# Graph layer pair, residual and layer norm on one core: written-out programs, gathers straight into two SBUF areas, rows normalised and scattered in place

## The edit

All five engine programs are Python loops with constant addresses and wait values. Source rows go into a ring of 4, target rows straight into YE, and aggregates straight into AGB, 49 slots of 4 x 96 words a partition; tiles that only stage A needs share the last slots of AGB. The index copies, the copy of targets (YE<-XD) and the round trip over agg_src are gone. Target transposes run one slot after the sources; one chunk moves from B1 to stage A. C2, YN, CE and OUTR are gone: rows are finished in Y (a ring of 4), AGB and YE. In B2 two banks alternate for each of sources, message and products, and the order of TensorE and VectorE is new.

```diff
-            def slot_a(g):
-                ...
-                pool.tensor_copy(idx_s[:, g.par, :], srci[:, bass.ds(g.n * Q, Q)]).then_inc(idx_copied, 1)
-                pool.tensor_copy(idx_d[:, g.par, :], dsti[:, bass.ds(g.n * Q, Q)]).then_inc(idx_copied, 1)
-                pool.wait_ge(idx_copied, g.n * 2 + 2)
-                ...
-                gather(XD, xrows, idx_d, g.par, NP - 1, xd_in)
-                ...
-                gather(XG, xrows, idx_s, g.par, NP - 1, xg_in)
+            sources(0)
+            sources(1)
+            for g in range(G):
+                targets(g)
+                if g + 2 < G:
+                    sources(g + 2)
...
+                gather(ag(g), table1, aggi, g, EP, ag_in[g % 4])
```

SyncE in B1:

```diff
-                if g.within(G - 1):
-                    load_dense(c.shift(1))
-                if g.within(G):
-                    sp.wait_ge(xg_in[c.par], (c.turn + 1) * 16 * Q)
-                    sp.dma_start(agg_src[...], XG[...]).then_inc(agg_out[c.par], 16)
-                if g.shift(-2).within(G):
-                    store_dense(c.shift(-2), True)
+                if c + 1 < C:
+                    load_dense(c + 1)
+                if 0 <= c - 2 < C:
+                    store_dense(c - 2)
```

TensorE in B2 (products and message hold the matmuls of before):

```diff
-            def slot_b2(s):
-                r = s.shift(-1)
-                if s.within(G):
-                    ...
-                    turn_group(XG, s.par, p_src, src_turned)
-                if r.within(G):
-                    ...                      # products of r
-                if s.within(G):
-                    ...                      # message of s
+            front(0)
+            message(0)
+            for g in range(G):
+                if g + 1 < G:
+                    front(g + 1)
+                    message(g + 1)
+                products(g)
```

VectorE in B2:

```diff
-                add root to sources of s; sum_e(t); leaky of s; stats_e_of(t); mean_var_e_of(t)
-                leaky_e(r); scan(e); copy_rows_to(t); rstd_e_of(t)        # r = s - 1, t = s - 2
+                if 0 <= g < G:
+                    add_root(g)              # both passes: the sum, then the leaky one (xs_ready)
+                if 0 <= g - 2 < G:
+                    rstd_e_of(g - 2)
+                if 0 <= g < G:
+                    scan(g + G, msg_banks[g % 2])
+                if 0 <= g - 1 < G:
+                    leaky_e(g - 1)           # waits for c2e_act of g - 1
+                    sum_e(g - 1)
+                    stats_e_of(g - 1)
+                    mean_var_e_of(g - 1)
```

More of the change, by code:

```diff
@@ L34 @@
 BK = EP // P
+NA = G + 1
+NB = C - NA
+XR = 4
+YR = 4
 FLT_MAX = 3.4028234663852886e38
@@ L37 @@
 EPS = 1e-5
-assert C == 2 * G and G % 2 == 1 and HN == GE and EP > E and NP < 1 << 17
+assert HN == GE and EP > E and NP < 1 << 17 and NB < G
 ALU = mybir.AluOpType
@@ L44 @@
 I32 = mybir.dt.int32
[L47 to L67, removed]
 def build(nc, xrows, xcols, ea_t, src_q, dst_q, dst_next_q, src_flat, dst_b, dst_prev_b, dst_shift_b,
@@ L77, in sem, with sems @@
             return ctx.enter_context(nc.semaphore(name))
-        def sem2(name):
-            return [sem(name + "0"), sem(name + "1")]
+        def sems(name, n):
+            return [sem(f"{name}{i}") for i in range(n)]
         table1 = nc.dram_tensor("table1", [EP + 1, D], F32).ap()
@@ L86, in build, with early, ye, ag @@
         z1_dst = nc.dram_tensor("z1_dst", [G, D, GE], F32).ap()
-        agg_src = nc.dram_tensor("agg_src", [G, P, Q * D], F32).ap()
+        AGB = sb("AGB", [P, G * Q * D])
+        YE = sb("YE", [P, G * Q, D])
+        SLOT = Q * D
+        FREE = 26
+        def early(slot, shape, dt=F32, at=0):
+            n = 1
+            for k in shape:
+                n *= k
+            words = n // 2 if dt == BF16 else n
+            ap = AGB[:, slot * SLOT + at:slot * SLOT + at + words]
+            if dt != F32:
+                ap = ap.bitcast(dt)
+            if len(shape) == 2:
+                ap = ap.rearrange("p (a b) -> p a b", a=shape[0])
+            elif len(shape) == 3:
+                ap = ap.rearrange("p (a b c) -> p a b c", a=shape[0], b=shape[1])
+            return ap
+        XG = early(G - XR, [XR, Q, D])
+        ROW = early(G - XR - 2, [2, Q, D])
+        XDT = early(G - XR - 5, [2, GE])
+        junk_v = early(G - XR - 8, [2, BK])
+        junk_a = early(G - XR - 8, [2, BK], at=2 * BK)
+        SB = early(G - XR - 11, [2, GE], I32)
+        GEQ = early(G - XR - 13, [2, GE], BF16)
+        dstn, dstb, dstp, dsts, edge_i, lane_i, turn_i = (early(27, [G * Q], I32, at=i * G * Q) for i in range(7))
+        steps = early(27, [BK + 1], at=7 * G * Q)
+        runs = early(27, [BK], at=7 * G * Q + BK + 1)
+        zrow = early(FREE, [D])[0:1, :]
+        w12 = early(FREE, [D], at=D)
+        w1b_t = early(FREE, [D + 1], at=2 * D)[0:D, :]
+        def ye(g):
+            return YE[:, g * Q:(g + 1) * Q, :]
+        def ag(g):
+            return AGB[:, g * SLOT:(g + 1) * SLOT].rearrange("p (q f) -> p q f", q=Q)
         wm = [sb("wm1", [P, D]), sb("wm2", [P, D])]
@@ L266, in build @@
[L266 to L273, removed]
-        block = ctx.enter_context(nc.Block())
[L277 to L285, removed]
+        weights_in, index_in, buckets_in = sem("weights_in"), sem("index_in"), sem("buckets_in")
@@ new lines, in load_dense, with load_marks, load_attributes @@
+                sp.dma_start(XT[0:D, c % 2, :], xcols[:, c * CN:(c + 1) * CN]).then_inc(xt_in[c % 2], 16)
+            def load_marks(e):
+                g = e % G
+                if e > 1:
+                    sp.wait_ge(scanned, e - 1)
+                sp.dma_start(RUN[:, e % 2, :], same_run[g * GE:(g + 1) * GE].partition_broadcast(D)).then_inc(run_in[e % 2], 16)
+            def load_attributes(e):
+                g = e % G
+                if e > 1:
+                    sp.wait_ge(msg_mm, e - 1)
+                sp.dma_start(XS[D:P, e % 2, :], ea_t[:, g * GE:(g + 1) * GE]).then_inc(ea_in[e % 2], 16)
@@ L424, in _ @@
-            run_slots(sp, slot_b2, 1, 0)
-            for par in (0, 1):
-                sp.wait_ge(y_out[par], 16 * G)
+                if g > 1:
+                    sp.wait_ge(geq_ready, g - 1)
+                sp.dma_start(SB[:, g % 2, :], src_flat[g * GE:(g + 1) * GE].partition_broadcast(P)).then_inc(srcs_in[g % 2], 16)
+            load_dense(0)
+            for s in range(NA + 1):
+                if s < G:
+                    load_marks(s)
+                    load_attributes(s)
+                    load_sources(s)
+                if 0 <= s - 3:
+                    store_dense(s - 3)
+                if 0 <= s - 1 < G:
+                    store_root(s - 1)
+                    store_rows(s - 1)
+                if 0 <= s - 2 < G:
+                    store_z1(s - 2)
+                if s + 1 <= NA:
+                    load_dense(s + 1)
@@ new lines, in load_root, with load_z1, load_group @@
+            def load_root(g):
+                if g > 1:
+                    sp.wait_ge(agg_sum, g - 1)
+                sp.dma_start(RT[:, g % 2, :], root_src[g, :, :]).then_inc(root_in[g % 2], 16)
+            def load_z1(g):
+                if g > 1:
+                    sp.wait_ge(c2e_mm, g - 1)
+                sp.dma_start(HD[0:D, g % 2, :], z1_dst[g, :, :]).then_inc(hd_in[g % 2], 16)
+            def load_group(g):
+                load_root(g)
+                load_attributes(g + G)
+                load_z1(g)
+                load_marks(g + G)
@@ new lines, in _ @@
+            for t in range(NB + G):
+                c, g = NA + t, t - NB
+                if c + 1 < C:
+                    load_dense(c + 1)
+                if 0 <= c - 2 < C:
+                    store_dense(c - 2)
+                if t == 1:
+                    for par, turns in ((0, G // 2 + 1), (1, G // 2)):
+                        sp.wait_ge(root_out[par], 16 * turns)
+                        sp.wait_ge(hd_out[par], 16 * turns)
+                    load_group(0)
+                    load_group(1)
+                if g >= 0 and g + 2 < G:
+                    load_group(g + 2)
@@ L428, in _ @@
+            for i in range(YR):
+                sp.wait_ge(y_out[i], 16 * len(range(i, C, YR)))
         @block.gpsimd
         def _(pool):
-            pool.memset(zrow[:], 0.0).then_inc(const_set, 1)
+            pool.memset(zrow, 0.0).then_inc(const_set, 1)
             pool.memset(epsc[:], EPS).then_inc(ident_set, 1)
@@ L462, in _, with sources @@
-            run_slots(pool, slot_a, 1, 0)
+                        out=to[:, q, :], out_offset=None, in_=rows,
+                        in_offset=bass.IndirectOffsetOnAxis(ap=idx[:, g * Q + q:g * Q + q + 1], axis=0),
+                        bounds_check=bound, oob_is_err=False).then_inc(done, 16)
+            def sources(g):
+                if g >= XR:
+                    pool.wait_ge(xg_in[g % XR], g // XR * 16 * Q)
+                    pool.wait_ge(src_turned, g - XR + 1)
```

(282 more changed lines are left out.)

742 lines of the change are left out of this document (187 added, 555 removed).

## The program it belongs to

```python
# x (100000, 96), src and dst (25000,) with dst sorted, edge_attr_32 (25000, 32), all float32
def conv(x, src, dst, edge_attr, W_msg, W_edge, W_root, b):
    msg = x[src] @ W_msg + edge_attr @ W_edge
    agg = jax.ops.segment_max(msg, dst, num_segments=x.shape[0])
    agg = jnp.where(jnp.isneginf(agg), 0.0, agg)
    return agg + x @ W_root + b

c1 = leaky_relu(conv(x,  src, dst, edge_attr, W1_msg, W1_edge, W1_root, b1))
c2 = leaky_relu(conv(c1, src, dst, edge_attr, W2_msg, W2_edge, W2_root, b2))
out = layernorm(x + c2, axis=-1)                 # mean and variance over 96, eps 1e-5
```

## The kernel as it stood

| what | value |
|---|---|
| time, median of 3 | 1270.53 us |
| the profiled execution: its own time, its span | 1271.98 us, 1270.1 us |
| busy: PE, DVE, ACT, POOL | 989.0, 960.2, 797.2, 829.0 us |
| granted TensorE clock, mean | 0.905 |
| DMA: moved, mean rate | 230.52 MB, 181 GB/s |
| first gather of the aggregates (chain that ended last) | 605.43 us |
| first read of agg_src (the same) | 969.63 us |

### One profiled run, no edit

One profiled execution on the slowest core, in us unless ns is written; L12 is line 12 of the kernel. 1 busy time (PEld: TensorE's weight loads), 2 busy tenths in 40 slices (PEclk: granted clock), 3 DMA queues, 4 the chain that ended last, 5 costly groups with the idle time before them and its releaser, 6 DMA issues.

```text
span 1270.1 us, 28709 instructions
## 1 busy us (share of the span) xinstructions
PE 989.0 (78%) x5883; PEld 689.6 (54%) x5883; DVE 960.2 (76%) x3864; ACT 797.2 (63%) x2114; POOL 829.0 (65%) x939
## 2 busy tenths in 40 slices
PE   3888789788788888897688878787786777777772
PEld 2545555555455555554465656565554666665661
DVE  5868868778778788687576767677766888898893
ACT  2868768777678778687375656566554455554552
POOL 6777767777677767771655555565651577776775
PEclk9988878988888888798898889899997999999996
DMA  4767767877777777675677878787886555665660
GB/s 120 225 191 216 227 190 213 238 204 210 219 199 210 221 209 222 198 217 165 103 178 158 172 148 159 149 155 172 155 151 185 165 173 183 184 188 177 186 194 28
DMA packets 124775, 230.52 MB, mean 181 GB/s; under 512 B 26727, under 2 KB 53294, under 8 KB 124757
## 3 DMA queue, kind: packets, MB, share of 16 engines
q1 hardware_dynamic: 99668, 193.61, 47.9%
q0 software_dynamic: 25088, 36.72, 21.2%
HBM read 135.65 MB, written 86.80 MB: 175 GB/s over the span
## 4 chain that ended last, share of the span: by engine, by line
DMA 19%; issue 13%; DVE 8%; PE 5%; POOL 4%; DVEq 1%; ACT 1%; POOLq 1%; SPq 0%; ACTq 0%
DMA XG<-table,idx_s 11%; DMA agg_src<-XG 6%; POOL XG L440 4%; DVE SC L917 2%; DMA out_rows<-OUTR,idx_o 2%; PE p_row L649 2%; DVE STE L1049 1%; PE p_row L651 1%; PE p_row L650 1%; DVE YE L1041 1%; DVE CE L1036 1%; DVE MVE L1056 1%; ACT CE L802 1%; DMA XG<-agg_src 0%; POOL out_rows L491 0%
## 5 line engine op out<-in xcount | busy, mean ns | idle before, releaser
L440 POOL DMA_INDIRECT XG<-table,idx_s x196 | 198.3, 1012 | 149.0 <-DMA agg_src<-XG 80.0
L491 POOL DMA_INDIRECT out_rows<-OUTR,idx_o x196 | 199.6, 1018 | 99.8 <-issue 87.3
L708 ACT ACTIVATE YN<-Y,NM,RS 128x96 f32<-128x96 f32 x686 | 260.9, 460 | 6.0 <-DVE NM L897 3.5
L440 POOL DMA_INDIRECT XD<-in_xrows,idx_d x196 | 198.6, 1013 | 95.8 <-issue 50.4
L517 PE MATMUL p_h<-XT,wr 128*96 128x512 f32 x294 | 187.9, 726 | 77.7 <-DMA XT<-in_xcols 77.6
L440 POOL DMA_INDIRECT XG<-in_xrows,idx_s x196 | 200.0, 1020 | 59.7 <-issue 57.3
L855 DVE SCALAR_TENSOR_TENSOR H<-H 96x512 f32<-96x512 f32 x147 | 100.1, 681 | 101.8 <-ACT H L754 92.8
L870 DVE TENSOR_TENSOR Y<-p_x,C 128x384 f32<-128x384 f32 x147 | 80.7, 549 | 123.5 <-PE p_x L527 123.5
L553 PE MATMUL p_src<-ident,XG 128*96 128x128 f32 x392 | 69.6, 307 | 96.3 <-DMA XG<-in_xrows,idx_s 89.7
L879 DVE BATCH_NORM_STATS2 ST<-Y 128x6 f32<-128x96 f32 x784 | 143.1, 243 | 0.4 <-DVE Y L870 0.3
L649 PE MATMUL p_row<-wr,HDR 128*128 128x96 f32 x392 | 80.2, 287 | 58.4 <-DVE SC L917 58.4
(11 more groups left out here) (129 smaller groups left out, 2427.6 us busy)
## 6 DMA issues: line engine op xcount, KB each, us to landing
XT<-in_xcols SPq DMA_DIRECT2D x98, 384.0 KB
out_rows<-YN SPq DMA_DIRECT2D x98, 384.0 KB
RUN<-same_run SPq DMA_DIRECT2D x98, 192.0 KB
SB<-in_src_flat SPq DMA_DIRECT2D x49, 256.0 KB
YE<-XD SPq DMA_DIRECT2D x49, 192.0 KB, 2.7
root_src<-RT SPq DMA_DIRECT2D x49, 192.0 KB
table<-ROW SPq DMA_DIRECT2D x49, 192.0 KB
z_dst<-HD SPq DMA_DIRECT2D x49, 192.0 KB, 2.8
```

The costliest lines, as they stand in the source:

```text
L440: pool.indirect_dma_start(out=to[:, par, q, :], out_offset=None, in_=rows, in_offset=bass.IndirectOffsetOnAxis(ap=idx[:, par, q:q + 1], ax ...
L491: pool.indirect_dma_start(out=out, out_offset=bass.IndirectOffsetOnAxis(ap=idx_o[:, g.par, q:q + 1], axis=0), in_=OUTR[:, g.par, q, :], in ...
L708: last = act.activation(YN[:, c.par, r, :], Y[:, c.par, r, :], ACT.Identity, bias=NM[:, c.par, r:r + 1], scale=RS[:, c.par, r:r + 1])
```

## Expected

The prediction took GpSimd to bound stage A, TensorE B1 and a closed loop across engines B2: 1270 - 55 - 60 + 170 = 1325 us, taken as 1305 for some overlap and a less crowded B1, range 1245 to 1350.

## On the chip

New time over old: 1.1811, so slower.

The changed kernel takes 1501.75 us (median of 4 runs, 1498.16 to 1506.0) against 1270.78 us before in the same comparison: 1.1811 times as long, 95% interval 1.1778 to 1.1844. The profiled execution has a span of 1499.1 us; the mean granted TensorE clock falls from 0.905 to 0.839. DMA moves less (202.88 MB instead of 230.52) and slower (135 GB/s in the mean).

The account below looks back on a forecast made before the run.

Parts of the forecast that it names:

- Stage A, 55 us less: Stage A, paced by GpSimd: a slot falls from 11.7 to 10.6 us, the stage about 55 us shorter despite one chunk more.
- B1, 60 us less: Dense chunks in B1: without the round trip a slot falls from 7.4 to 6.3 us for 48 chunks, about 60 us less.
- B2, 170 us more: Second layer's groups in B2: the new order closes a loop, 9 us a group instead of 5.5, some 170 us more.
- an overlap in VectorE's passes and a less crowded B1: VectorE's passes in the B2 loop overlap somewhat and B1 is less crowded, taking the sum from 1325 to 1305 us.
- The way to be faster: B1 falls to 5.5 us and the B2 loop closes in 8.2 us, giving 1235 us; chance of faster 0.20.

## Review

### Why the prediction was right about the side and wrong about the size

The forecast was 1305 us, between 1245 and 1350, and slower with a chance of 0.76; measured were 1501.75. The main cause of the loss is the new order in B2: TensorE does the message of group g+1 ahead of the products of g, and VectorE reaches add_root of g+1 (the sources' rows, which the message multiplies) only behind the tail of g-1 (leaky, sum and statistics of its rows), so the engines work one after the other, 10.1 us a group instead of 5.5. Putting the products back ahead of the message, and nothing else, took the kernel from 1501.75 to 1309.45 us. The second cause is the gathers of the aggregates in B1, which crowd out the loads of XT, the input of the dense chunks; giving the sources without an incoming edge different rows to read took it to 1328.13 us. That kernel leaves out the zero that these sources should read, so its values are not the reference's; it shows the cause and is no cure. The different rows together with a B2 in which VectorE does add_root of g+1 right after the scan of g, and TensorE transposes the sources two groups ahead, gave 1124.68 us, 377 us less than the kernel after.

- **Stage A, 55 us less: right.** It ended 52.6 us earlier. GpSimd set the pace at 10.7 us a slot, 10.6 were said.
- **B1, 60 us less: wrong, and this is the step that failed.** It said that without the round trip over DRAM (each gathered group copied out before its buffer could be used again) TensorE's 5.8 us a chunk would bound the stage. The stage took 63.5 us more: 124 us of the 177 between the sum of the terms, 1325, and the measured time. That the round trip set the pace before is borne out: from 600 to 970 us the chain that ended last in the kernel before is 38.2% landings of gathers and 20.1% copies to DRAM. What was left out, put at nothing without a reason, is what the gathers themselves do to the DMA engines. 79.8% of the sources have no incoming edge and read the same zero row. A packet of these gathers lasted 0.57 us against 0.11 us for gathers of random rows, by each queue's packets and share of time. In the kernel before, which read the same row, a packet lasted 0.38 us and such packets held 40.6% of the DMA engines between 600 and 800 us; its two buffers and the wait for each group's copy to DRAM, seen as pure cost, also kept the number in flight low. With the wait gone and up to four groups in flight they held 76.8%, a load of XT took 20 to 26 us, and TensorE ran a chunk in 15 us. With one group in flight instead of four the kernel took 1331.49 us, with the row still shared; with four allowed and different rows 1328.13 us. So it takes both. In 200 us of the crowded stretch the engines served 4285 gather packets and 3507 others, 1.2 to one, and the others lasted 0.14 us each, no longer than the 0.15 us in the kernel with different rows: the loads lost their time waiting behind slow packets, not on their own way. The Trainium skill ("DMA: Bandwidth & Descriptors", section "Queues, rings and completion order") says that a DMA engine goes round the queues that have work, packet by packet; the two counts fit that, though no run shows the order of the packets.
- **B2, 170 us more: the mechanism right, the size too small.** The prediction named a loop of message, products, ScalarE's copy, VectorE's tail and add_root, 9 us in series, and the chain shows it link by link; but it took 10.1 us, and the stage grew by 218.1 us. The term that was off is TensorE's. Message and products were taken at 1.0 and 2.8 us, from a stretch with a granted clock of 1.00. In the loop TensorE stands still while ScalarE and VectorE work, and the granted clock was 0.72, so part of the matmuls ran at 1.2 GHz instead of 2.4 (a message 2.02 us in one turn, 1.10 in the next): message and products took 6.05 us in one turn, 5.41 in the next. The rest of the turn, 4.35 us, was below the 5.3 in the sum. At the clock of before a turn would be about 3.8 + 4.35 = 8.2 us, an estimate from the prediction's 1.0 and 2.8 and this trace; the low clock then costs some 2 us a group, about 95 us of the 218. No run changed the clock and left the order. With the products back ahead of the message the granted clock was 1.00 without any other help. The Trainium skill ("TensorE: Matmul & The Clock Gate", section "What's actually happening") says that idling throttles the array to half its rate and activity releases it; the two clocks agree with that.
- **From the sum to the forecast.** The terms gave 1325 us, and 20 were taken off for an overlap in VectorE's passes and a less crowded B1. Neither came. With the measured 63.5 for B1 and 218.1 for B2 the terms give 1270 - 52.6 + 63.5 + 218.1 = 1499 us.
- **The way to be faster** (B1 at 5.5 us a chunk, the loop in 8.2 us, 1235 us; by its own figures 1270 - 55 - 99 + 132 = 1248) needed gathers that leave the loads alone and TensorE at its full clock in the loop. The program gave neither: 0.57 us a packet in B1, a granted clock of 0.72 in B2. With different rows to read a chunk of B1 took 5.1 us.

What stays open: why a packet that reads the shared row takes longer, and why 0.57 us with four groups in flight but 0.31 with one. What the shared row cost the kernel before was not tried by itself, so the 1124.68 us are no measure of the change against it. The two cures that keep the values, one group in flight and the products ahead of the message, were not run together.

### What to carry to other kernels

When a wait is removed, ask what it held back: here a round trip that looked like pure cost also kept a stream of slow gathers from filling the DMA queues. A default index that most lanes share ("read the zero row") is a place to look when gathers are slow; compare a gather's share per packet with that of a random gather. When a program is reordered, follow one item through the in-order engines and back to the start: double banks do nothing if the next item's first step stands behind this item's last one, and the idle time in such a loop can also cost matmul clock (0.72 here against 1.00 once the products left it).

### What the runs showed of the hardware that was not expected

- The same gather, with equally large packets, ran at 0.11 us a packet when the sources without an incoming edge read 8678 different rows and at 0.57 us when these, four of five indices, named one row; with one group in flight instead of four it was 0.31 us.
- The DMA engines can be 93% busy at 88 GB/s; at 64% they moved 188 GB/s in the same stage with different rows. What was slow was one queue's packets; those of the loads and stores lasted 0.14 and 0.15 us.
- TensorE's granted clock was 0.72 in a loop in which it was busy for 63% of the time and idle for some 4 us at a stretch, apart from the transposes of the next group, and 1.00 when the same matmuls were spread over 6.13 us a group.
